# Another order on TensorE and VectorE in the edge pipeline of a graph network layer

## The chip, the cores and the metric

The kernel runs on one core of a Trainium2 chip. The metric is the device time of one execution in microseconds, here the median of three runs. A profile of one more execution shows where the time goes.

## The reference

`x` has 50,000 nodes of 64 features. There are 50,000 edges, sorted by their target `dst`; `src` is any node. Cut to what matters:

```python
msg = relu(x[src] + edge_attr) + EPS
m = segment_max(msg, dst)                    # per node and feature
e = exp(msg - m[dst])
alpha = e / segment_sum(e, dst)[dst]
agg = segment_sum(alpha * msg, dst)          # N x 64
h = relu(layer_norm((agg + x) @ W1.T + b1, g1, be1)) @ W2.T + b2
out = layernorm(x + h)
```

Since the edges are sorted, each segment operation is a running operation along the edges that starts anew where `dst` changes.

## The kernel before

**Edge stage.** The edges are cut in two halves, one on partitions 0 to 63 and one on 64 to 127 (feature by half), and each half in NI = 49 groups of 512 edges. A step handles one group of both halves. Its work is a software pipeline: each engine runs the function `edges` once a slot, and in slot j it does parts of several steps (`slot.step(1)` is step j+1, `slot.step(-2)` is j-2). The first and last slots are unrolled, the others are a loop of RE = 4 slots. Every engine takes its instructions in the order in which they are written; semaphores tie the engines together.

For one step the parts are, with the line of each:

- POOL (L495) issues 8 gathers of 128 rows each, `x[src]` into `x_src`, in a ring of 4: the gathers of step j wait until `e_sum` of step j-4 is done (L487). SP loads `edge_attr` into `e_sum` (L426) and stores finished rows to `seg_rows` (L432).
- VectorE adds the two (L776, `e_summed`). TensorE turns the sum in four 128x128 transposes into `msg_ps` (L933, `turned`).
- VectorE runs the max scan (L704, `maxed`). TensorE makes the difference of neighbouring maxima in PSUM (L890, L892 and L894, `drop_made`); ScalarE takes its exponential (L1022) and that of message minus maximum (`below`, L732; L1025).
- VectorE weighs the messages (L713) and runs the two sum scans (L721, L738). ScalarE makes the reciprocal (L1031, L1033).
- VectorE multiplies (L749, `quot`, `divided`). TensorE spreads a mask into PSUM (L904) and turns `quot` back (L908). VectorE multiplies the mask by the late quotients (L756) and holds the result along the segment with a scan (L764, `held`). TensorE turns that back (L911); ScalarE copies both to `row_out` (L1048).
- Beside this TensorE counts edges per node with eight matmuls of one-hot matrices (L918), made by VectorE (`hot_c`, L781) and ScalarE (L1057, L1063), two and three steps ahead. L880 spreads the mask of the step after (`same`), copied by ScalarE (L1018).

In a slot, TensorE goes through L880, L890 to L894, L904, L908, L911, L918, L933, and VectorE through L704, L713, L721, L732, L738, L749, L756, L764, L776, L781.

**Once, near the end,** the counts are summed: `count_up_to` (L656 to L667) and `find_block_starts` (L673 to L679) in VectorE's slot 47, with two small matmuls of TensorE between them (L926, L927), and `find_pair_rows` (L685 to L694) in slot 48.

**Merge and node stage.** When all rows are stored, POOL writes two merged cells (L505), then gathers rows for 98 blocks of 512 nodes (L518); VectorE, TensorE and ScalarE do the two layers and norms (`nodes`).

## Time and profile before

| | us |
|---|---|
| median of 3 runs | 956.03 |
| lowest and highest | 954.58 to 956.97 |
| the profiled execution's own time | 959.65 |
| its span, first to last instruction | 957.9 |
| VectorE busy | 754.1 (79%) |
| TensorE busy | 736.1 (77%) |
| ScalarE busy | 712.4 (74%) |
| POOL busy | 578.1 (60%) |

The shares are averages over two stages that are bound differently. Slices 3 to 23 of the page are the edge stage, slices 26 to 40 the node stage. An engine's wait is shown in brackets behind the instruction it stood before, with the instruction that ended it; "issue" is time in which the profile shows nothing that it waited for.

### The profile page before, as it was taken

The page shows a single profiled execution, that of the slowest core. Times are in us where ns is not written, and L with a number is a line of the kernel's source. Part 1 is how long each engine was busy: PE and PEld are TensorE (multiplying, and loading weights), DVE is VectorE, ACT ScalarE, POOL GpSimd, SP SyncE. Part 2 cuts the span into 40 slices and gives each one's busy share as a digit, 9 for nine tenths or more (in the row PEclk, how much of TensorE's full clock was granted, in tenths as well). Part 3 has the DMA queues.
Part 4 walks back from the last instruction along what each step waited for, and adds up shares of the span by engine and source line. Part 5 has one row for each costly group of instructions (what it writes and reads, how often), then busy time and mean ns, then how long its engine had stood idle before and what let it go on. Part 6 is the DMA issues. An engine that isn't in the chain of part 4 may idle for free.

```text
span 957.9 us, 14310 instructions
## 1 busy us (share of the span) xinstructions
PE 736.1 (77%) x3014; PEld 444.3 (46%) x3014; DVE 754.1 (79%) x1303; ACT 712.4 (74%) x1570; POOL 578.1 (60%) x602
## 2 busy tenths in 40 slices
PE   1577776768777857767677751999999999999996
PEld 1233433334333334333333320666666666666664
DVE  5688778887788887888878881588888888888887
ACT  0576677676776677766677530799999999999997
POOL 7777777777777776677766002755555555555540
PEclk9966677675757587676776665899999999999998
DMA  6334334433344433344334113233333444444431
GB/s 105 49 80 92 92 92 114 102 91 92 90 98 108 99 91 89 95 111 97 90 89 108 44 44 96 80 115 111 112 107 110 115 112 107 110 115 107 112 97 49
DMA packets 157188, 91.42 MB, mean 95 GB/s; under 512 B 71339, under 2 KB 147749, under 8 KB 157157
## 3 DMA queue, kind: packets, MB, share of 16 engines
q1 hardware_dynamic: 131890, 64.54, 24.3%
q0 software_dynamic: 18880, 25.73, 13.6%
q10 hardware_dynamic: 6392, 0.90, 0.7%
q14 instruction: 20, 0.16, 0.1%
q8 instruction: 6, 0.10, 0.0%
HBM read 52.31 MB, written 38.79 MB: 95 GB/s over the span
## 4 chain that ended last, share of the span: by engine, by line
ACT 22%; DVE 12%; issue 11%; PE 10%; DMA 1%; DVEq 1%; ACTq 0%; POOL 0%; SPq 0%; POOLq 0%
ACT below L1091 7%; ACT e_msg L1073 6%; DVE row_out L849 3%; ACT z_sq L1078 3%; ACT o_t L1096 2%; DVE hold L764 2%; PE psum L962 2%; ACT z_log L1101 2%; PE psum L918 2%; PE psum L890 2%; PE psum L911 1%; DVE psum L756 1%; PE psum L933 1%; PE psum L892 1%; DVE state L738 1%
## 5 line engine op out<-in xcount | busy, mean ns | idle before, releaser
L495 POOL DMA_INDIRECT x_src<-in_x_dram,src_idx x368 | 362.3, 985 | 122.9 <-issue 108.6
L518 POOL DMA_INDIRECT log_d<-seg_rows,pair_row x196 | 186.4, 951 | 154.9 <-DVE o_sum L825 107.8
L1057 ACT ACTIVATE off_p<-node_ids,minus_p 128x128 bf16<-128x128 bf16 x392 | 119.2, 388 | 25.8 <-DVE mid_int L613 25.8
L704 DVE TENSOR_TENSOR_SCAN state<-same_bc,state,psum 128x512 f32<-128x512 f32 x49 | 62.8, 1281 | 83.1 <-PE psum L933 83.1
L890 PE MATMUL psum<-state,ident 128*128 128x512 f32 x98 | 86.5, 979 | 46.3 <-DVE state L704 46.3
L962 PE MATMUL psum<-below,mean_w 128*128 128x512 f32 x196 | 110.6, 646 | 10.8 <-ACT below L1091 4.7
L816 DVE SCALAR_TENSOR_TENSOR e_msg<-psum,b_c,e_exp 128x512 f32<-128x512 f32 x98 | 73.6, 751 | 51.1 <-ACT e_exp L1086 51.1
L954 PE MATMUL psum<-w_t,e_msg 128*128 128x64 f32 x784 | 108.3, 281 | 1.7 <-ACT e_msg L1073 1.7
L1048 ACT ACTIVATE row_out<-psum,eps_col 128x1024 f32<-128x1024 f32 x49 | 54.6, 1114 | 71.8 <-PE psum L911 71.8
L911 PE MATMUL psum<-ident,hold 128*128 128x128 f32 x196 | 46.9, 384 | 72.8 <-DVE hold L764 72.8
L970 PE MATMUL psum<-o_t,w_t 128*128 128x256 f32 x392 | 101.7, 382 | 0.5 <-ACT o_t L1096 0.5
L1022 ACT ACTIVATE psum<-psum 128x512 f32<-128x512 f32 x49 | 28.5, 582 | 98.5 <-PE psum L894 98.5
L954 PEld LDWEIGHTS psum<-w_t,e_msg 128*128 128x128 f32 x784 | 94.9, 191 | 13.5 <-ACT e_msg L1073 1.9
L970 PEld LDWEIGHTS psum<-o_t,w_t 128*128 128x128 f32 x392 | 75.1, 192 | 52.6 <-issue 46.6
L1073 ACT ACTIVATE e_msg<-e_msg,vecs 128x512 f32<-128x512 f32 x98 | 78.5, 801 | 2.5 <-issue 2.1
L918 PE MATMUL psum<-hot_c,hot_p 128*128 128x196 bf16 x392 | 70.3, 353 | 8.9 <-DVE hot_c L781 8.9
L892 PE MATMUL psum<-state,minus_ident 128*128 128x512 f32 x98 | 75.6, 869 | 0.0
L911 PEld LDWEIGHTS psum<-ident,hold 128*128 128x128 f32 x196 | 29.5, 187 | 85.9 <-DVE hold L764 85.9
L1091 ACT ACTIVATE below<-psum,b_c 128x512 f32<-128x512 f32 x98 | 65.7, 670 | 2.2 <-PE psum L970 2.2
L1084 ACT ACTIVATE e_exp<-psum,eps_col 128x512 f32<-128x512 f32 x98 | 65.4, 667 | 1.8 <-PE psum L962 1.8
L764 DVE TENSOR_TENSOR_SCAN hold<-same_bc,hold,psum 128x512 f32<-128x512 f32 x48 | 61.4, 1280 | 4.5 <-DVE psum L756 1.7
L1086 ACT ACTIVATE e_exp<-e_exp 128x512 f32<-128x512 f32 x98 | 61.8, 631 | 3.1
(172 smaller groups left out, 1437.7 us busy)
## 6 DMA issues: line engine op xcount, KB each, us to landing
seg_rows<-row_out SPq DMA_DIRECT2D x98, 256.0 KB, 2.9
x_src<-in_x_dram SPq DMA_DIRECT2D x97, 128.0 KB
out_dram<-row_out SPq DMA_DIRECT2D x97, 128.0 KB, 1.8
e_sum<-in_edge_attr_dram SPq DMA_DIRECT2D x91, 128.0 KB, 2.5
x_src<-in_x_dram,src_idx POOLq DMA_INDIRECT x368, 2.5
log_d<-seg_rows,pair_row POOLq DMA_INDIRECT x196, 2.6
e_sum<-in_edge_attr_dram ACTq DMA_DIRECT2D x6, 128.0 KB, 4.1
x_src<-in_x_dram,src_slot POOLq DMA_INDIRECT x24, 2.9
```

What stands on the lines that cost most here:

```text
L495: nc.gpsimd.indirect_dma_start(out=x_src[:, slot, k, half, :], out_offset=None, in_=x, in_offset=bass.IndirectOffsetOnAxis(ap=which, axis= ...
L518: nc.gpsimd.indirect_dma_start(out=agg[:, j % 4, 2 * q:2 * q + 2, :].rearrange("p k c -> p (k c)"), out_offset=None, in_=seg_rows[0:NO_ROW ...
L890: t.matmul(drop_ps[:, s.slot % 2, :], ident[:, :], state[:, 0, late(s.slot)], start=True, stop=False, skip_group_check=True)
L892: t.matmul(drop_ps[:, s.slot % 2, :], minus_ident[:, :], state[:, 0, now(s.slot)], start=False, stop=False, skip_group_check=True)
L911: ins = t.transpose(back_ps[:, 0, k * P:(k + 1) * P], hold[:, q.slot % 2, k * P:(k + 1) * P], ident[:, :])
L918: ins = t.matmul(count_ps, hot_p[:, h.slot % 2, n, :], hot_c[:, h.slot % 2, n // 2, :, n % 2], start=(h.known and h.j == 0 and n == 0), st ...
L954: ins = t.matmul(y_ps[:, s.slot % 2, k * C:(k + 1) * C], h_n[:, s.slot % 2, k % 2, k // 2, :], w2_t[:, :], start=False, stop=(k == G - 1), ...
L962: t.matmul(var_ps, mean_w[:, :], sq[:, s.slot % 2].rearrange("p r n -> p (r n)"), start=True, stop=True).then_inc(var_made, 1)
L970: ins = t.matmul(h_ps[:, s.slot % 4, half, :], w1_t[:, half, :], o_t[:, s.slot % 2].rearrange("p q n -> p (q n)"), start=True, stop=True)
L1057: ins = a.activation(off_p[:, 2 * k + half, :], node_ids[:, :], ACT.Abs, bias=minus_p[:, bass.ds(h.j * G + k, 1), half])
L1073: a.activation(hv, hv, ACT.Relu, bias=vecs[:, 2:3], scale=vecs[:, 1:2]).then_inc(h_relu, 1)
L1091: a.activation(sq[:, s.slot % 2], h_ps[:, s.slot % 4], ACT.Square, bias=b1_c[:, 0:1]).then_inc(sq_made, 1)
```

## The change

TensorE turns the sums of the next step (before L933, now L923) between the transposes of the quotients and those of the held rows, instead of after the counts. VectorE adds the next step's rows (before L776, now L765) ahead of the hold scan (before L764, now L772) instead of behind it. `count_up_to` moves with the addition; `find_block_starts` stays behind the hold scan; `find_pair_rows` moves from behind the max scan of slot 48 to behind its hold scan. ScalarE takes the exponential of `below` ahead of that of the difference. No instruction is added or removed, and no wait is changed. The new file has other line numbers from L704 on; the sections up to the prediction use those of before unless they say "now".

```diff
--- before.py
+++ after.py
@@ -704,8 +704,6 @@
                     v.tensor_tensor_scan(state[:, 0, now(s.slot)], same_bc[:, s.slot, :], msg_ps[:, s.slot % 2, :],
                                          state[:, 0, 0:1] if s.known and s.j == 0 else state[:, 0, end_of(s.slot)],
                                          ALU.mult, ALU.max).then_inc(maxed, 1)
-                if s and s.known and s.j == NI - 1:
-                    find_pair_rows()
                 r = slot.step(-1)
                 if r:
                     dve.wait_ge(e_made, r.j + 1)
@@ -756,6 +754,16 @@
                     v.tensor_tensor(back_ps[:, 0, :], back_ps[:, 0, :], quot[:, late(q.slot)], ALU.mult).then_inc(starts_made, 1)
                     if q.slot == RE - 1 and not (q.known and q.j == NI - 1):
                         v.tensor_copy(quot[:, 0:1], quot[:, RE * GROUP:]).then_inc(quot_carried, 1)
+                n = slot.step(1)
+                if n and n.known and n.j == NI - 1:
+
+                    count_up_to()
+                if n:
+                    dve.wait_ge(gathered[n.slot], 128 * n.turn + 128)
+
+                    dve.wait_ge(attr_here[n.slot], 32 * n.turn + (48 if n.known and n.j == NI - 1 else 32))
+                    v.tensor_tensor(e_sum[:, n.slot], e_sum[:, n.slot], x_src[:, n.slot], ALU.add).then_inc(e_summed, 1)
+                if q:
                     first_hold = q.known and q.j == 0
                     wait(dve, turned_back, q.j - 1)
                     dve.wait_ge(starts_made, q.j + 1)
@@ -764,16 +772,11 @@
                     v.tensor_tensor_scan(hold[:, q.slot % 2, :], same_bc[:, q.slot, :], back_ps[:, 0, :],
                                          0.0 if first_hold else hold[:, 1 - q.slot % 2, GROUP - 1:GROUP],
                                          ALU.mult, ALU.add).then_inc(held, 1)
-                n = slot.step(1)
                 if n and n.known and n.j == NI - 1:
 
-                    count_up_to()
                     find_block_starts()
-                if n:
-                    dve.wait_ge(gathered[n.slot], 128 * n.turn + 128)
-
-                    dve.wait_ge(attr_here[n.slot], 32 * n.turn + (48 if n.known and n.j == NI - 1 else 32))
-                    v.tensor_tensor(e_sum[:, n.slot], e_sum[:, n.slot], x_src[:, n.slot], ALU.add).then_inc(e_summed, 1)
+                if s and s.known and s.j == NI - 1:
+                    find_pair_rows()
                 h = slot.step(3)
                 if h:
 
@@ -906,6 +909,21 @@
                     pe.wait_ge(divided, q.j + 1)
                     for k in range(G):
                         t.transpose(back_ps[:, 1, k * P:(k + 1) * P], quot[:, now(q.slot)][:, k * P:(k + 1) * P], ident[:, :])
+                s = slot.step(1)
+                if s and s.known and s.j == NI - 1:
+
+                    pe.wait_ge(p_dve, SUMS_MADE)
+                    t.matmul(below_ps, before_w[:, :], upto[:, :, 1], start=True, stop=True)
+                    t.matmul(total_ps, ones[:, :], upto[:, :, 1], start=True, stop=True).then_inc(p_pe, 1)
+                if s:
+                    pe.wait_ge(e_summed, s.j + 1)
+
+                    wait(pe, weighed, s.j - 1)
+                    for k in range(G):
+                        ins = t.transpose(msg_ps[:, s.slot % 2, k * P:(k + 1) * P],
+                                          e_sum[:, s.slot, k].rearrange("p h c -> p (h c)"), ident[:, :])
+                    ins.then_inc(turned, 1)
+                if q:
                     pe.wait_ge(held, q.j + 1)
                     for k in range(G):
                         ins = t.transpose(back_ps[:, 0, k * P:(k + 1) * P], hold[:, q.slot % 2, k * P:(k + 1) * P], ident[:, :])
@@ -919,20 +937,6 @@
                                        start=(h.known and h.j == 0 and n == 0),
                                        stop=(h.known and h.j == NI - 1 and n == 2 * G - 1), skip_group_check=True)
                     ins.then_inc(counted, 1)
-                s = slot.step(1)
-                if s and s.known and s.j == NI - 1:
-
-                    pe.wait_ge(p_dve, SUMS_MADE)
-                    t.matmul(below_ps, before_w[:, :], upto[:, :, 1], start=True, stop=True)
-                    t.matmul(total_ps, ones[:, :], upto[:, :, 1], start=True, stop=True).then_inc(p_pe, 1)
-                if s:
-                    pe.wait_ge(e_summed, s.j + 1)
-
-                    wait(pe, weighed, s.j - 1)
-                    for k in range(G):
-                        ins = t.transpose(msg_ps[:, s.slot % 2, k * P:(k + 1) * P],
-                                          e_sum[:, s.slot, k].rearrange("p h c -> p (h c)"), ident[:, :])
-                    ins.then_inc(turned, 1)
 
             pipeline(pe, edges, NI, RE, 2, 2)
 
@@ -1018,11 +1022,11 @@
                     a.activation(same_bc[:, s.slot, :], same_ps, ACT.Copy).then_inc(same_copied, 1)
                 s = slot.step(0)
                 if s:
-                    act.wait_ge(drop_made, s.j + 1)
-                    a.activation(c_ps[:, s.slot % 2, :], drop_ps[:, s.slot % 2, :], ACT.Exp).then_inc(c_made, 1)
                     act.wait_ge(below_made, s.j + 1)
                     wait(act, a_made, s.j - 1)
                     a.activation(e_exp[:, s.slot % 2, :], below[:, s.slot % 2, :], ACT.Exp).then_inc(e_made, 1)
+                    act.wait_ge(drop_made, s.j + 1)
+                    a.activation(c_ps[:, s.slot % 2, :], drop_ps[:, s.slot % 2, :], ACT.Exp).then_inc(c_made, 1)
                 r = slot.step(-1)
                 if r:
```

How the instructions stand on TensorE in one slot of the loop, from the difference (L890) on. L890 and L892 make it from the maxima (`state`), L904 spreads a mask, L908 turns `quot`, L911 turns `hold`, L918 counts, L933 turns `e_sum`, L880 spreads the next mask. Before:

```order
L904 MATMUL psum<-masks,pick 128x512
L908 MATMUL psum<-ident,quot 128x128 [waits divided]
L908 MATMUL psum<-ident,quot 128x128 x3
L911 MATMUL psum<-ident,hold 128x128 [waits held]
L911 MATMUL psum<-ident,hold 128x128 x3
L918 MATMUL psum<-hot_c,hot_p 128x196 [waits hot_c_made,hot_p_made]
L918 MATMUL psum<-hot_c,hot_p 128x196 x7
L933 MATMUL psum<-ident,e_sum 128x128 [waits weighed,e_summed]
L933 MATMUL psum<-ident,e_sum 128x128 x3
L880 MATMUL psum<-masks,pick 128x512
L890 MATMUL psum<-state,ident 128x512 [waits a_made,maxed]
```

Now:

```order
L907 MATMUL psum<-masks,pick 128x512
L911 MATMUL psum<-ident,quot 128x128 [waits divided]
L911 MATMUL psum<-ident,quot 128x128 x3
L923 MATMUL psum<-ident,e_sum 128x128 [waits weighed,e_summed]
L923 MATMUL psum<-ident,e_sum 128x128 x3
L929 MATMUL psum<-ident,hold 128x128 [waits held]
L929 MATMUL psum<-ident,hold 128x128 x3
L936 MATMUL psum<-hot_c,hot_p 128x196 [waits hot_c_made,hot_p_made]
L936 MATMUL psum<-hot_c,hot_p 128x196 x7
L883 MATMUL psum<-masks,pick 128x512
L893 MATMUL psum<-state,ident 128x512 [waits a_made,maxed]
```

The turn of `e_sum` moved ahead of the wait for `held`; the transposes of `hold`, the counts and the mask now stand between it and the next difference.

VectorE in slot 47, where the counts are summed, before:

```order
L756 TENSOR_TENSOR psum<-psum,quot 128x512 [waits divided,partner_spread]
L764 SCALAR_TENSOR_TENSOR hold<-same_bc,hold,psum 128x512 [waits held,starts_made,turned_back]
L656 TENSOR_SCALAR codes<-psum 128x196 [waits counted]
L667 TENSOR_TENSOR upto<-upto 128x98 [waits p_dve]
L673 COPY block_n<-psum 128x98 [waits p_pe]
L679 TENSOR_TENSOR block<-block,psum 128x98 [waits p_dve]
L776 TENSOR_TENSOR e_sum<-e_sum,x_src 128x512 [waits attr_here0,gathered0]
L704 SCALAR_TENSOR_TENSOR state<-same_bc,state,psum 128x512 [waits drop_made,snapped,same_copied,turned]
```

Now (the instructions between L656 and L667 and between L673 and L679 are the same and are left out in both):

```order
L754 TENSOR_TENSOR psum<-psum,quot 128x512 [waits divided,partner_spread]
L656 TENSOR_SCALAR codes<-psum 128x196 [waits counted]
L667 TENSOR_TENSOR upto<-upto 128x98 [waits p_dve]
L765 TENSOR_TENSOR e_sum<-e_sum,x_src 128x512 [waits attr_here0,gathered0]
L772 SCALAR_TENSOR_TENSOR hold<-same_bc,hold,psum 128x512 [waits held,starts_made,turned_back]
L673 COPY block_n<-psum 128x98 [waits p_pe]
L679 TENSOR_TENSOR block<-block,psum 128x98 [waits p_dve]
L704 SCALAR_TENSOR_TENSOR state<-same_bc,state,psum 128x512 [waits drop_made,snapped,same_copied,turned]
```

The addition stands ahead of the hold scan here as in every slot, the first half of the count sums ahead of it, and the second half behind the hold scan.

## Rows read from the trace of the kernel before

**Rows 1.** The page: TensorE clock in 40 slices of 23.9 us, in tenths of 2.4 GHz.
```profile
PEclk9966677675757587676776665899999999999998
```

**Rows 2.** By stretch: from:to, length, busy (x instructions), PEclk, DMA share, GB/s.
```profile
300.00:400.00 100.00, 71.25 (x245) 37.36 (x245) 81.73 (x97) 68.19 (x145) 72.14 (x76) 0.69 0.41 97
308.70:312.90 4.20, 4.20 (x6) 1.22 (x6) 3.99 (x5) 1.62 (x2) 3.19 (x4) 0.50 0.85 213
348.20:351.00 2.80, 2.80 (x15) 2.62 (x16) 1.41 (x2) 1.56 (x3) 1.16 (x2) 0.50 0.08 12
351.10:354.40 3.30, 2.24 (x7) 0.77 (x5) 3.04 (x4) 3.27 (x9) 2.51 (x3) 1.00 0.63 137
```

**Rows 3.** Timeline, VectorE and TensorE, one slot of the edge stage: start us, us, what, [idle before].
```profile
307.28 1.28 DVE L704 TENSOR_TENSOR_SCAN state<-same_bc,state,psum 128x512 f32<-128x512 f32 x1 [1.90 <-PE psum L933]
308.62 2.07 PE L890 MATMUL psum<-state,ident 128*128 128x512 f32 x2 [0.84 <-DVE state L704]
312.73 0.63 PE L904 MATMUL psum<-masks,pick 6*128 x1
313.40 0.70 DVE L756 TENSOR_TENSOR psum<-psum,quot 128x512 f32<-128x512 f32 x1 [0.71 <-PE psum L904]
314.19 1.28 DVE L764 TENSOR_TENSOR_SCAN hold<-same_bc,hold,psum 128x512 f32<-128x512 f32 x1
315.38 0.67 DVE L776 TENSOR_TENSOR e_sum<-e_sum,x_src 128x512 f32<-128x512 f32 x1
315.52 1.12 PE L911 MATMUL psum<-ident,hold 128*128 128x128 f32 x4 [1.12 <-DVE hold L764]
315.97 0.97 DVE L781 TENSOR_TENSOR hot_c<-col_ids,dst_c 128x1568 bf16<-128x1568 bf16 x1
316.43 1.51 PE L918 MATMUL psum<-hot_c,hot_p 128*128 128x196 bf16 x8
318.73 0.60 PE L880 MATMUL psum<-masks,pick 6*128 x1
318.84 1.28 DVE L704 TENSOR_TENSOR_SCAN state<-same_bc,state,psum 128x512 f32<-128x512 f32 x1 [1.90 <-PE psum L933]
```

**Rows 4.** The same view in two other slots: the difference; turns to mask.
```profile
162.25 0.66 PE L911 MATMUL psum<-ident,hold 128*128 128x128 f32 x4 [1.57 <-DVE hold L764]
163.97 0.38 PE L880 MATMUL psum<-masks,pick 6*128 x1
...
352.70 1.12 PE L890 MATMUL psum<-state,ident 128*128 128x512 f32 x2 [1.06 <-DVE state L704]
354.84 0.38 PE L904 MATMUL psum<-masks,pick 6*128 x1
```

**Rows 5.** Timeline of POOL: first gathers of steps 3 and 30, and a longer one.
```profile
37.38 1.43 POOL L495 DMA_INDIRECT x_src<-in_x_dram,src_idx  x1 [0.30 <-issue]
...
315.60 1.27 POOL L495 DMA_INDIRECT x_src<-in_x_dram,src_idx  x1 [0.30 <-issue]
317.18 0.94 POOL L495 DMA_INDIRECT x_src<-in_x_dram,src_idx  x1 [0.30 <-issue]
```

**Rows 6.** Line L495 by itself: waits for e_sum (us, times); issue to landing.
```profile
  DVE e_sum L776: 14.0, 17
DMA to landing us min/median/max: 2.4/2.5/3.7
```

**Rows 7.** Timeline of VectorE: scan 2, then slot 47 and scan 48.
```profile
53.70 1.28 DVE L704 TENSOR_TENSOR_SCAN state<-same_bc,state,psum 128x512 f32<-128x512 f32 x1
...
552.42 0.34 DVE L656 TENSOR_SCALAR codes<-psum 128x196 int32<-128x196 f32 x1
555.41 0.26 DVE L673 COPY block_n<-psum 128x98 f32<-128x98 f32 x1 [1.26 <-PE psum L927]
556.58 0.68 DVE L776 TENSOR_TENSOR e_sum<-e_sum,x_src 128x512 f32<-128x512 f32 x1
558.47 1.28 DVE L704 TENSOR_TENSOR_SCAN state<-same_bc,state,psum 128x512 f32<-128x512 f32 x1 [1.21 <-PE psum L933]
```

## The prediction

> **What bounds the kernel now.** I read the page first: the clock line [rows 1] parts the run into an edge stage (slices 3 to 23, mean clock well under full) and a node stage at full clock. The change touches only the first. There, by stretch [rows 2], no engine is full: of 100 us VectorE is busy 81.7, POOL 72.1, TensorE 71.3, ScalarE 68.2. So a chain of waits through several engines sets the step, and the timeline of one slot [rows 3] shows it. The max scan starts at 307.28 and again at 318.84, 11.56 us later. Each time VectorE stood 1.90 us before it, for the turn of `e_sum` (L933). That turn stands on TensorE behind the held rows (L911, from 315.52) and the counts (L918), and they stand behind the hold scan (L764). Behind the scan come the difference (L890 to L894) and the mask (L904, to 313.36), for which L756 waits 0.71 us, and then the hold scan again. The circle is closed.
>
> From scan 2 at 53.70 to scan 48 at 558.47 [rows 7] it is 46 intervals of 10.97 us on average, the last with the count sums in it.
>
> **POOL is the second thing to see.** The first gather of step 3 starts at 37.38, that of step 30 at 317.18 [rows 5], and between them POOL never waits: 279.80 / 27 = 10.36 us per step of 8 gathers. Most last 0.94 us with 0.30 between. A few are stretched, as 1.27 at 315.60, which ends at 316.87 while L781 runs (315.97 to 316.94). Over the whole stage POOL waited for `e_sum` only 14.0 us, 17 times [rows 6]. So POOL is 0.5 us a step faster than the circle and no more.
>
> **The change, step by step.**
>
> *The turn moves ahead of the hold.* Its input comes 1.2 us earlier relative to the hold, and it no longer waits for 911 and 918. The 1.90 us before the scan go. What is late next depends on TensorE's clock.
>
> *TensorE's circle at 1.2 GHz*, from the difference of one slot to that of the next, by [rows 3]: difference and mask 308.62 to 313.36, 4.74; to L756 0.04; L756 to the hold scan 0.79 plus the addition put between, 0.59 (the spacing of L776 and L781), 1.38; hold scan 1.28; to L911 0.05; held rows and counts 315.52 to 317.94, 2.42; mask L880 0.60. Sum 10.51 us. Before it was 11.56: the turn (about 0.8 of it visible) and the scan with its wait (1.34 + 0.1) left the circle, the addition (0.59) and the uncovered mask (0.60) came in.
>
> *With the clock at 2.4 GHz* in the difference it takes 2.52 instead of 4.74 (352.70 to 355.22), and held rows to mask 2.10 instead of 3.02 (162.25 to 164.35) [rows 4]. Then VectorE sets the pace: scan to L756 without its 0.71 wait is 5.41, then 1.38, 1.19, and 0.97 for L781, 8.95 us. The clock is a mix: 0.69 over 100 us [rows 2]. In the timeline, of the 47 differences from scan 2 on, 10 ran wholly low (4.74, as 308.62), 15 wholly high (2.5, as 352.70) and 22 changed in between (about 4.2). By that mix: (10 x 10.51 + 22 x 9.97 + 15 x 8.95) / 47 = 9.76 us a step. I take 9.8 as an estimate.
>
> *So POOL becomes the bound.* 9.8 is less than POOL's 10.36. POOL's lead at step 3 is some 10 us: its last gather starts about 9 after 37.38 and lands 2.5 later, near 50 with a stretch or two, and the addition comes 8 after scan 2, near 61. It is used up after 10 / 0.56 = 18 steps. From then on the addition waits for gathers, and the last steps come when POOL delivers them.
>
> The sum: the first gather of step 48 would start at 37.38 + 45 x 10.36 = 503.6, its eighth 8.9 later at 512.5, landed 2.5 us after issue [rows 6], 515.0. Then addition 0.59, hold scan 1.20, `find_block_starts` 1.17 (555.41 to 556.58 [rows 7]), 0.2 for waits: scan 48 at 518.2 instead of 558.47. That is 40.3 us less. Everything behind scan 48 stays as long as it was: the four instructions of `find_pair_rows` go from one side of seven others of VectorE to the other in an unbroken row.
>
> *The count sums.* The first half (552.42 to about 554.2) and TensorE's two small matmuls move ahead of a wait for gathers that lasts anyway: nothing. If that cover were missing, 1.8 us. The second half is in the sum.
>
> *ScalarE's swap*: nothing. ScalarE is busy 68 of 100 us, some 3 us a slot are free, and both results are used a slot later. If that slack were gone, the one that comes second would be late by the other's length, bounded by its share of the busy time, well under 1 us.
>
> *SP and POOL's own lists* are the same. With the turn earlier in the slot SP's next load goes earlier; loads are three steps ahead and need nothing.
>
> *The unknown: POOL when VectorE waits on it.* The phase between L781 and the gathers is then fixed. The bounds: never stretched, 8 x (0.94 + 0.30) = 9.9, say 10.0; one gather held for a whole L781 every step, 0.97 more, 10.97. From landing 2.5, addition 0.59 and hold 1.19, L781 would start 4.3 after the eighth gather's start, when the fourth next is 0.7 us away: a small stretch or a medium one, 10.2 to 10.55. I take the average of the free run, 10.36. Over the 27 or so locked steps the bounds are worth -10 and +16 us.
>
> The Trainium skill, SBUF — State Buffer, section "Who interferes with whom", says that a VectorE instruction with two SBUF inputs contends with a GpSimd instruction that reads SBUF, and that the one that comes second is blocked for the whole instruction. By that the addition (two SBUF inputs) would stretch gathers too, and now at a place of its own, one more stretch of about 0.3 a step: 10.66, and scan 48 at 532, worth 27 us and not 40. The trace speaks against it: the gather of 315.60 started inside the addition (315.38 to 316.05); held until 316.05 and then 0.94 long it would have ended at 316.99, and it ended at 316.87 [rows 3, 5]. So the sum goes without it.
>
> In total 959.65 - 40.3 = 919.4 for the profiled execution. Its own time is 3.6 over the median of the three, so the forecast is **916 us**. Differences under about 0.3% (3 us) can't be told from none.
>
> **The rivals.**
>
> *TensorE paces, at the low clock.* Each step is 10.5, up to 10.8 if registers and waits, now hidden by 0.84 us of idle time before L890, show between L880 and L890. Scan 48 is then at 53.70 + 46 x 10.5 + 2 = 538.7 (10.8: 552.5), a time of 936 (950). For it: POOL's margin is only 0.56, and denser work is not itself a higher clock. Against it: in 348.2 to 351.0 TensorE, at 0.50, did nothing but turns and counts without a gap, and 351.1 to 354.4 was at 1.00 [rows 2], though the stretch before was just these; now turns, counts, mask and difference stand in one row of 8 us. The Trainium skill, TensorE: Matmul & The Clock Gate, Part 4, says that a transpose doesn't count as busy for the clock; by that the two turns add nothing, and this rival, 936, is what it gives.
>
> *POOL is stretched more*, by L781, the addition or L749 each at its own phase: 10.6 to 10.9 a step in the locked part, 923 to 931.
>
> *Slower.* Held rows, counts and mask now stand between the hold scan and the difference with nothing to cover them; before, 0.84 us of idle time before L890 did. If every hand-over there (hold to L911, L911 to L918, L918 to L880, L880 to L890) costs 0.2 to 0.3 more at the low clock than the overlapping rows show, the step is 11.3, scan 48 is at 53.70 + 46 x 11.3 + 2 = 575.5, and the time is 973. It decides from a step of 10.93 on. For it: L933 to scan needed such a hand-over too. Against it: [rows 3] has all but the last of them in it.
>
> *Nothing happens*: the wait for `e_sum` (now ahead of hold) moves all of the circle back by as much as the turn gains. The 0.71 us before L756 would then grow. By the sum above only 0.59 of 1.9 comes back. About 955.
>
> **How the numbers follow.** Forecast (POOL paces from mid-stage, 906 to 925): 0.72. TensorE paces wholly or for the most part (925 to 950): 0.15. More stretch (923 to 931): 0.07. No change: 0.03. Slower: 0.03. The range 906 to 932 holds the forecast, the stretch and the better third of TensorE's case, a little over 8 in 10. Faster 0.94, same 0.03, slower 0.03.
>
> **What the changed profile would show.** POOL: no waits for `e_sum` at all, gathers from 5 us to about 513 without a pause. VectorE: the idle time has gone from the max scan to the addition (now L765), released by the gather's DMA, in the second half of the stage, and is nil or before L754 in the first. Steps of 9 to 10.5 us up to about step 20, then 10.2 to 10.6. TensorE's clock over 100 us at 0.7 or more. The stretch from scan 48 to the first `o_sum` as long as before. I'd be wrong if POOL still waits in the last third (TensorE paces), if the idle time is before the max scan, or if gathers are stretched twice a step.

## The result and the profile after

| | before | after |
|---|---|---|
| median of 4 runs, us | 956.5 | 943.93 |
| lowest and highest | 954.58 to 959.89 | 941.77 to 944.44 |
| the profiled execution's own time | 959.65 | 943.75 |
| scan 48 starts at | 558.47 | 541.46 |

The ratio is 0.9861 (95% interval 0.9828 to 0.9893). The change is faster, by 12.6 us of the medians, a little over 1%; the forecast was 40 us, 4%. 943.93 lies outside the range 906 to 932. In the profiled executions scan 48 comes 17.0 us earlier, but 23.3 later than the forecast's 518.2, and everything behind it takes 1.1 us more than before (400.5 and 399.4 from scan 48 to the end of the span). Of the 28 us by which the forecast missed, 23.3 thus lie in the edge stage and 1.1 behind it. The other 3.6 are what the forecast took off because the profiled execution of before was that much over its median; after's is not (943.75 against 943.93).

On the page of after, the clock line (against [rows 1]) and the chain that ended last, by engine and by line:

```profile
PEclk9978777776776777677778755999999999999998
...
POOL 44%; ACT 22%; issue 21%; DVE 6%; PE 4%; DMA 2%; DVEq 0%; ACTq 0%; POOLq 0%; SPq 0%
POOL x_src L495 43%; ACT below L1095 7%; ACT e_msg L1077 6%; DVE row_out L852 4%; ACT z_sq L1082 3%; ACT o_t L1100 2%; PE psum L966 2%; ACT z_log L1105 2%; ACT e_exp L1088 1%; DMA seg_rows<-mrg,cut_at 1%; DVE hold L772 1%; PE psum L974 0%; 
```

POOL holds 44% of the chain, nearly all of it as gathers of the edge stage. What VectorE waited for in 400 us of that stage:

```profile
engine line waited for: us in total, times, longest us
DVE e_sum L765 <- DMA x_src<-in_x_dram,src_idx: 57.9, 37, 3.0
DVE psum L754 <- PE psum L907: 15.6, 18, 1.2
```

and POOL, from 5 to 520 us, in the same view:

```profile
POOL x_src L495 <- issue: 115.5, 379, 0.3
POOL x_src L495 <- DMA src_slot<-in_src_dram: 1.7, 1, 1.7
```

The twelve gathers behind 520 us, up to 534.8, have nothing but "issue" before them either. POOL never waits for `e_sum` any more (14.0 us before, [rows 6]), and VectorE stands no more before the max scan but before the addition, for the DMA of the gathers. So POOL sets the pace, as forecast. But it is slower than forecast. The gathers in 400 us of the stage, as a group (count, busy us, mean ns of one):

```profile
L495 POOL DMA_INDIRECT x_src<-in_x_dram,src_idx x296 | 311.2, 1051 | 90.2 <-issue 90.2
```

296 gathers in 400 us are 10.81 us for 8. From step 3 to step 48 the mean is 10.86, where the forecast took 10.36. The timeline of one slot, VectorE and POOL with the rows of TensorE and ScalarE left out, shows where it goes:

```profile
168.47 0.67 DVE L747 TENSOR_TENSOR quot<-state,log_d 128x512 f32<-128x512 f32 x1
168.69 1.26 POOL L495 DMA_INDIRECT x_src<-in_x_dram,src_idx  x1 [0.30 <-issue]
...
170.01 0.70 DVE L754 TENSOR_TENSOR psum<-psum,quot 128x512 f32<-128x512 f32 x1 [0.88 <-PE psum L907]
170.25 0.94 POOL L495 DMA_INDIRECT x_src<-in_x_dram,src_idx  x1 [0.30 <-issue]
...
171.43 0.69 DVE L765 TENSOR_TENSOR e_sum<-e_sum,x_src 128x512 f32<-128x512 f32 x1 [0.65 <-DMA x_src<-in_x_dram,src_idx]
171.50 1.43 POOL L495 DMA_INDIRECT x_src<-in_x_dram,src_idx  x1 [0.30 <-issue]
...
172.03 1.27 DVE L772 TENSOR_TENSOR_SCAN hold<-same_bc,hold,psum 128x512 f32<-128x512 f32 x1
...
173.22 0.95 DVE L784 TENSOR_TENSOR hot_c<-col_ids,dst_c 128x1568 bf16<-128x1568 bf16 x1
173.24 1.75 POOL L495 DMA_INDIRECT x_src<-in_x_dram,src_idx  x1 [0.30 <-issue]
```

The gathers of 168.69, 171.50 and 173.24 last 1.26, 1.43 and 1.75 us; the one of 170.25 lasts 0.94. The three long ones began while VectorE ran L747 (`quot`), L765 (the addition) or L784 (`hot_c`). These have two inputs in SBUF. Take the end of each and add 0.82: 168.47 + 0.67 + 0.82 = 169.96 (the gather ends at 169.95); 171.43 + 0.69 + 0.82 = 172.94 (172.93); 173.22 + 0.95 + 0.82 = 174.99 (174.99). The gather of 170.25 ran under L754, which has an input in PSUM, and was not touched. It is so in the whole trace. From step 3 on, 45 gathers began well inside `quot`, 12 inside the addition and 34 inside `hot_c` (0.05 us or more behind the start, and 0.13 or more ahead of the end), and each lasted over 1.08. In the same way 142 began inside VectorE's other instructions, and none lasted over 0.96.

**The rule as these traces show it:** a gather that begins inside such an instruction is held until that instruction ends, and ends 0.82 us after it (one that begins in its last 0.12 us has its normal 0.94). The same holds in the trace of before: 18 gathers began 0.09 to 0.49 us after the start of L776, and each ended 0.80 to 0.82 us after its end. The one that the prediction used as a counterexample is among them: 316.05 + 0.82 = 316.87 [rows 3, 5].

The Trainium skill, SBUF — State Buffer, section "Who interferes with whom", has this rule: "A DVE instruction with two SBUF inputs contends with a GpSimd instruction that reads SBUF", and the one that is second is blocked and not slowed. The traces agree for a gather that comes second, for all three instructions, float and bf16. For VectorE as the second they show a short block only. Ten gathers of after began up to 0.045 us behind the addition's start and ran free, and those additions took 0.72 to 0.77 us instead of 0.69. Where the gather began 0.03 us or more ahead, the addition took its 0.68 to 0.69, though the gather ran on beside it.

I sum what each gather lasts over its normal 0.94 us and put it to the instruction that ended 0.82 us before it. From step 3 on, in us (number of gathers):

| | before | after |
|---|---|---|
| held by `hot_c` | 7.9 (14) | 18.2 (47) |
| held by `quot` | 2.3 (8) | 15.2 (45) |
| held by the addition | 4.9 (18) | 5.7 (13) |
| sum | 15.1 | 39.1 |

Before, POOL ran past VectorE at a drifting phase and was hit now and then. Now VectorE waits for POOL each step, so the phase stands still, and `quot` and `hot_c` each hit one gather in nearly every step.

**How much they hit is decided at one place.** In after, the addition starts 1.57 us (mean of 36) after the end of the step's eighth gather, because it waits for that gather to land. POOL begins the second gather of the next step at 0.30 + 1.25 = 1.55. The two nearly coincide. In the slot of 171.43 the gather comes 0.07 us after the addition, is held (1.43), and the next one begins with L784 and is held for all of it (1.75). The other outcome, same rows:

```profile
311.43 0.94 POOL L495 DMA_INDIRECT x_src<-in_x_dram,src_idx  x1 [0.30 <-issue]
311.45 0.71 DVE L765 TENSOR_TENSOR e_sum<-e_sum,x_src 128x512 f32<-128x512 f32 x1 [0.80 <-DMA x_src<-in_x_dram,src_idx]
...
312.68 0.94 POOL L495 DMA_INDIRECT x_src<-in_x_dram,src_idx  x1 [0.30 <-issue]
313.27 0.94 DVE L784 TENSOR_TENSOR hot_c<-col_ids,dst_c 128x1568 bf16<-128x1568 bf16 x1
...
313.93 1.11 POOL L495 DMA_INDIRECT x_src<-in_x_dram,src_idx  x1 [0.30 <-issue]
```

Here the gather is 0.02 us ahead and runs free, and L784 stretches one by 0.17 only. So steps come in two lengths: of the 41 intervals from scan 5 to scan 46, 30 are 10.3 to 10.8 and 11 are 11.6 to 11.9. Both can be summed from the parts. Eight gathers that nothing holds take 8 x 1.25 = 9.98 (0.944 + 0.303 each); `quot` adds 0.33; then either `hot_c` adds 0.16, 10.47, or the addition adds 0.50 and `hot_c` 0.81, 11.62. The few steps ahead of that, where POOL still had its lead, ran at 9.3, 8.8 and 8.8.

The count sums, VectorE in slot 47 (answers to [rows 7]):

```profile
536.36 0.35 DVE L656 TENSOR_SCALAR codes<-psum 128x196 int32<-128x196 f32 x1
...
537.85 0.26 DVE L667 TENSOR_TENSOR upto<-upto 128x98 f32<-128x98 f32 x1
538.51 0.69 DVE L765 TENSOR_TENSOR e_sum<-e_sum,x_src 128x512 f32<-128x512 f32 x1 [0.40 <-DMA x_src<-in_x_dram,src_idx]
539.12 1.27 DVE L772 TENSOR_TENSOR_SCAN hold<-same_bc,hold,psum 128x512 f32<-128x512 f32 x1
540.31 0.24 DVE L673 COPY block_n<-psum 128x98 f32<-128x98 f32 x1
...
541.28 0.26 DVE L679 TENSOR_TENSOR block<-block,psum 128x98 f32<-128x98 f32 x1
541.46 1.28 DVE L704 TENSOR_TENSOR_SCAN state<-same_bc,state,psum 128x512 f32<-128x512 f32 x1
```

The first half runs ahead of a wait of 0.40 us for gathers and is hidden. From the addition to scan 48 it is 2.95 us, as summed.

### The profile page after: what moved, and what is told of

The parts are those of the page before. It is cut to its first block, busy times and chain, and to the rows that moved or that the text cites. A ratio compares the mean times of both kernels' runs of the same rounds, so it can differ in the third digit from the quotient of the medians.

```text
span 942.0 us, 14310 instructions
## 1 busy us (share of the span) xinstructions
PE 723.4 (77%) x3014; PEld 435.4 (46%) x3014; DVE 750.1 (80%) x1303; ACT 709.9 (75%) x1570; POOL 601.9 (64%) x602
## 3 DMA queue, kind: packets, MB, share of 16 engines
q0 software_dynamic: 18880, 25.73, 13.9%
## 4 chain that ended last, share of the span: by engine, by line
POOL 44%; ACT 22%; issue 21%; DVE 6%; PE 4%; DMA 2%; DVEq 0%; ACTq 0%; POOLq 0%; SPq 0%
POOL x_src L495 43%; ACT below L1095 7%; ACT e_msg L1077 6%; DVE row_out L852 4%; ACT z_sq L1082 3%; ACT o_t L1100 2%; PE psum L966 2%; ACT z_log L1105 2%; ACT e_exp L1088 1%; DMA seg_rows<-mrg,cut_at 1%; DVE hold L772 1%; PE psum L974 0%; DVE z_var L844 0%; DMA x_src<-in_x_dram,src_idx 0%; ACTq L82 0%
## 5 line engine op out<-in xcount | busy, mean ns | idle before, releaser
L495 POOL DMA_INDIRECT x_src<-in_x_dram,src_idx x368 | 386.5, 1050 | 112.2 <-issue 112.2
L923 PE MATMUL psum<-ident,e_sum 128*128 128x128 f32 x196 | 43.2, 359 | 107.3 <-DVE e_sum L765 107.3
L765 DVE TENSOR_TENSOR e_sum<-e_sum,x_src 128x512 f32<-128x512 f32 x49 | 34.5, 704 | 65.9 <-DMA x_src<-in_x_dram,src_idx 65.9
L923 PEld LDWEIGHTS psum<-ident,e_sum 128*128 128x128 f32 x196 | 27.2, 176 | 119.2 <-DVE e_sum L765 89.6
L895 PE MATMUL psum<-state,minus_ident 128*128 128x512 f32 x98 | 64.3, 746 | 0.0
L929 PE MATMUL psum<-ident,hold 128*128 128x128 f32 x196 | 51.5, 414 | 16.5 <-DVE hold L772 15.2
L704 DVE TENSOR_TENSOR_SCAN state<-same_bc,state,psum 128x512 f32<-128x512 f32 x49 | 62.4, 1274 | 1.4 <-PE psum L923 1.4
```

The costliest lines, as they stand in the source:

```text
L495: nc.gpsimd.indirect_dma_start(out=x_src[:, slot, k, half, :], out_offset=None, in_=x, in_offset=bass.IndirectOffsetOnAxis(ap=which, axis= ...
L923: ins = t.transpose(msg_ps[:, s.slot % 2, k * P:(k + 1) * P], e_sum[:, s.slot, k].rearrange("p h c -> p (h c)"), ident[:, :])
```

## The experiments

**Theory 1:** POOL sets the pace and its gathers are held by VectorE instructions with two SBUF inputs; VectorE's waiting fixes the phase. **Rival 2:** the gathers are long for another reason (the engine's or the DMA's load), and VectorE's instructions only stand beside them. **Rival 3:** POOL isn't the bound at all; the circle through TensorE is.

Line numbers differ from kernel to kernel by a few; the names are the same. Diffs are against the changed kernel unless said. "POOL's step" is the mean over steps 3 to 48, "holds" the sum as in the table above. The kernel before was run beside each group of runs: medians 953.7 to 957.1.

**The chips.** 1 to 4 ran on one chip, 5 to 8 on a second, 9 to 12 on a third, 13 to 16 on a fourth, and the traces fall into two groups. In after, 13, 14 and 16 the addition starts 1.56 to 1.59 us after the end of the step's eighth gather (mean of steps 12 to 47). In 2, 3, 4, 7, 8, 10, 11 and 12 it is 1.47 to 1.50. (In 9 and 15 the gathers have long landed, 5 and 6 have a fill in between, and 1 has half the gathers.) The queue of the gathers differs in the same way. On the pages of after and of 11 (packets, MB, share of the 16 engines' span):

```profile
q0 software_dynamic: 18880, 25.73, 13.9%
q0 software_dynamic: 18880, 25.73, 11.6%
```

In us of the span these are 131 and 111. With all gathers in, it is 129 to 135 in before, after and 13 to 16, and 111 to 113 in every run on the other three chips. Call the two groups 1.57 and 1.49. The holds turn on hundredths of a microsecond, as shown above, so a run is to be compared within its group. The unedited change ran in the group 1.57 alone (943.93, and 940.05 in 13). In the other group the nearest to it is 11, the change without ScalarE's swap: 959.16 us, POOL's step 11.20, holds 27.2 (`hot_c`), 12.5 (addition) and 15.5 (`quot`), 55.2 in all. That the swap makes no difference beyond the noise is shown on the fourth chip only (13 and 14).

**1. Half the gathers.** SP loads the second half's rows as one block instead of POOL by four gathers. The rows are then those of other nodes, which leaves out the second half's gather.

```diff
+                    if not (s.known and s.j < EARLY):
+                        sp.dma_start(x_src[:, s.slot, :, 1, :], edge_rows(x, 0, s.j)).then_inc(near_here[s.slot], 16)
...
-                    for half in range(2):
+                    for half in range(2 if j < EARLY else 1):
```

> The changed kernel, but from step 3 on only the four gathers of the first half are made; the rows of the second half come as one contiguous load on SP's queue (so half of the messages are of other nodes than the reference's). Theory 1 (POOL paces the changed kernel: 10.86 us a step over steps 3 to 47, of which 9.98 are 8 undisturbed gathers and the rest are gathers held by VectorE's instructions with two SBUF inputs): POOL needs about 5.3 us a step, so the waits of the addition for gathers go, the steps fall to the circle through VectorE and TensorE, 9.0 to 10.0 us (8.8 was seen in slots 3 to 5 of the changed kernel), scan 48 comes near 470 to 510, and the time is 870 to 915. Rival (TensorE's circle paces and the DMA wait is only where the slack shows): no change of the time beyond 3 us. Rival (landing time or DMA load): a few us only.

Measured: 874.17 us, one run. What POOL waited for in 400 us:

```profile
POOL x_src L498 <- DVE e_sum L769: 163.7, 37, 5.3
```

POOL now has time (163.7 us of waiting). The steps are 8.8 to 10.0 us, 9.16 on average from scan 5 to scan 47, and scan 48 is at 471.9. The granted clock over 100 to 500 us was 0.78, against 0.73 in after. Rival 3 falls: without POOL's eight gathers the circle is 1.7 us shorter than the step of after (10.82 over the same scans but the last).

**2 to 4. One holder less.** 2 writes the reciprocal to PSUM, so `quot` has one SBUF input. 3 moves `hot_c` from behind the hold scan to behind `quot`, away from the addition. 4 does both.

```diff
-                    v.tensor_tensor(quot[:, now(q.slot)], state[:, 2, now(q.slot)], log_d[:, q.slot % 2, :],
+                    v.tensor_tensor(quot[:, now(q.slot)], state[:, 2, now(q.slot)], back_ps[:, 1, :],
...
-                    act.wait_ge(log_made, r.j + 1)
-                    a.activation(log_d[:, r.slot % 2, :], log_d[:, r.slot % 2, :], ACT.Exp, scale=-1.0).then_inc(inv_made, 1)
...
+                if r:
+                    act.wait_ge(log_made, r.j + 1)
+                    wait(act, rows_made, r.j)
+                    a.activation(back_ps[:, 1, :], log_d[:, r.slot % 2, :], ACT.Exp, scale=-1.0).then_inc(inv_made, 1)
```

> The changed kernel with ScalarE's reciprocal written to a PSUM bank that is free then (behind the copy of the rows), so that VectorE's quotient (L747) has one SBUF input and one in PSUM. Theory 1: the gather that starts about 0.2 us into L747 in nearly every step, 1.27 to 1.34 us long instead of 0.94, falls back to 0.94; 0.33 us a step less over some 42 steps, 14 us, so about 930 where the changed kernel has 944 (ratio to before 0.972). The other two stretches (L765, L784) stay: steps of 10.15 and 11.3 instead of 10.5 and 11.6. Rival 2 (any VectorE instruction, or DMA load, stretches gathers): the gather there stays 1.27, time 944.

> The changed kernel with VectorE's one-hot columns (L784) moved from behind the hold scan to between the quotient (L747) and L754, where VectorE waited 0.9 us for TensorE in half the slots. Theory 1: L784 there follows L747 without a gap, the gather held by L747 is held no second time, and the gather that L784 stretched by 0.16 or 0.81 is free: steps 10.3 and 10.8 instead of 10.5 and 11.6, about 15 to 18 us less, 926 to 929. If the gather held by L747 is held on through L784 (0.9 more in each step), POOL's step is 11.2 and the time is 958 or so. Rival 2: POOL's sum of stretches is the same, 944.

> Both edits of a2 and a3 together. Theory 1: 9.98 us a step, and 10.45 where the addition starts just ahead of a gather; 28 to 34 us under the changed kernel, 910 to 916, if the circle through TensorE keeps below 10 us; if it does not, 916 to 922 with waits of POOL for e_sum back in the profile. Rival 2: 944.

| | median us | ratio (95%) | scan 48 | POOL's step | holds: `hot_c`, addition, `quot` |
|---|---|---|---|---|---|
| 2 | 942.04 | 0.9864 (0.9822 to 0.9906) | 542.5 | 10.88 | 26.8, 13.1, 0 |
| 3 | 940.51 | 0.9866 (0.9814 to 0.9919) | 537.2 | 10.74 | 6.8, 13.0, 8.6 (and 5.7 by `quot` and `hot_c` together) |
| 4 | 924.79 | 0.9692 (0.9655 to 0.973) | 522.2 | 10.43 | 9.5, 10.1, 0 |

In 2 `quot` holds nothing, as the theory says, and yet the time is that of after, where 930 was expected. Two slots of 2, VectorE and POOL:

```profile
254.10 0.69 DVE L765 TENSOR_TENSOR e_sum<-e_sum,x_src 128x512 f32<-128x512 f32 x1 [1.11 <-DMA x_src<-in_x_dram,src_idx]
254.19 1.42 POOL L495 DMA_INDIRECT x_src<-in_x_dram,src_idx  x1 [0.30 <-issue]
...
255.90 0.95 DVE L784 TENSOR_TENSOR hot_c<-col_ids,dst_c 128x1568 bf16<-128x1568 bf16 x1
255.91 1.75 POOL L495 DMA_INDIRECT x_src<-in_x_dram,src_idx  x1 [0.30 <-issue]
...
261.50 0.66 DVE L747 TENSOR_TENSOR quot<-state,psum 128x512 f32<-128x512 f32 x1
261.73 0.95 POOL L495 DMA_INDIRECT x_src<-in_x_dram,src_idx  x1 [0.30 <-issue]
```

`quot` (261.50, from `psum`) leaves the gather of 261.73 at 0.95. The addition at 254.10 and `hot_c` at 255.90 hold one gather each, in 29 and 47 places. Beside after (5.7 and 18.2 us) it looks as if the saved 15 us had come back as longer holds. Beside 11, of the same group of chips, they did not come back: the two hold as much there (12.5 and 27.2) as in 2 (13.1 and 26.8), only `quot`'s 15.5 are gone, and the time is 17 us less (942.04 against 959.16). In the same way 3 is 19 us under 11 and 4 is 34 us under it. Expected of them were 14 (2), 15 to 18 (3) and 28 to 34 (4, the better case). So each cure was worth about what was expected, and the times expected missed, since they were counted from 944. This rests on 11 in place of the unedited change, which was not run on these chips.

In 3 `hot_c` stands right behind `quot`. Five gathers began in `quot` and were held on through `hot_c`, to 0.82 behind its end; they last 2.0 to 2.1 us and make the 5.7 of the table. The expectation had named this case, for every step; it came in 5 of 45.

**5, 6. A later addition.** A fill of 0.22 us between the wait and the addition, alone (5) and with both cures (6), to let the second gather go ahead.

```diff
+        nudge = sb("nudge", [P, 193])
...
+                    v.memset(nudge[:, :], 0.0)
                     v.tensor_tensor(e_sum[:, n.slot], e_sum[:, n.slot], x_src[:, n.slot], ALU.add).then_inc(e_summed, 1)
```

> The changed kernel with a short fill of a scratch tile (128x193, about 0.2 us, no input in SBUF) between VectorE's wait for the gathers and its addition. In the changed kernel the last gather of a step lands just when POOL starts the second gather of the next step; where that gather starts 0.05 to 0.2 us after the addition's start it is held (1.35 to 1.44 us), where it starts earlier it is not, and the hold decides which gather meets L784. Theory 1: with the fill the addition always starts behind the gather, so no gather is held by the addition (13 were, 5.7 us), the steps of 11.6 us disappear, all are 10.5 to 10.75, and the time is 5 to 12 us under the changed kernel, 932 to 939, although VectorE does more. If only the sum of VectorE's work counts (rival 2), it is 944 or up to 9 us more.

> The kernel of a4 with the same fill. Theory 1: its 23 gathers held by the addition (10.1 us) become none, the steps fall from 10.43 towards 10.0 to 10.2, and the time from 925 to 914 to 919; it is less than that if the circle through TensorE (8.6 to 9.9 us in the slots of a4 in which POOL does not pace) plus 0.2 comes up to it. Rival 2: no gain, 925 to 930.

Measured: 5 is 951.43 (0.9952, 0.992 to 0.9985), slower than after and 8 us under 11; 6 is 924.35 (0.9667, 0.961 to 0.9725), no better than 4. Both miss the time expected. One slot of 5:

```profile
358.73 0.22 DVE L766 MEMSET nudge<- 128x193 f32 x1 [2.75 <-DMA x_src<-in_x_dram,src_idx]
358.81 1.49 POOL L496 DMA_INDIRECT x_src<-in_x_dram,src_idx  x1 [0.30 <-issue]
358.87 0.63 DVE L767 TENSOR_TENSOR e_sum<-e_sum,x_src 128x512 f32<-128x512 f32 x1
```

The gather of 358.81 starts 0.06 us before the addition (358.87) and is held all the same, to 0.80 behind its end. In after none of the 22 that started up to 0.2 us before the addition was held; in 5 it happened to 21, up to 0.16 ahead of it. The start from which a gather is held lies 0.04 behind the addition's start in after and 0.12 to 0.16 ahead of it in 5, where the fill's own start is (0.14 ahead). So the moment from which a gather is held went with the fill's start and not with the addition's. That the addition claims its inputs while the fill ahead of it still runs is my reading of these rows; no run shows it by itself. The addition was to hold none and holds 29 gathers, 13.9 us, as in 11 (30, 12.5): the remedy fails in what it was made for. `hot_c`'s holds are 20.4 us, against 27.2 in 11 and 18.2 in after. Whether the fill is worth anything stays open, since 6 gained nothing on 4.

**7, 8. One instruction more, with two SBUF inputs or with one.** Behind `below` each slot adds two constants of SBUF (7), or a constant and the messages in PSUM (8), of the same shape and, by the rows, the same duration.

```diff
+                    v.tensor_tensor(spare[:, :, :], ones[:, :].rearrange("p (a c) -> p a c", a=1).broadcast_to((P, 4, P)),
+                                    ramp[:, :].rearrange("p (a c) -> p a c", a=1).broadcast_to((P, 4, P)), ALU.add)
```

In 8 the third line is `msg_ps[:, s.slot % 2, :].rearrange("p (a c) -> p a c", a=4), ALU.add)`.

> The changed kernel with one more VectorE instruction a slot behind L730: the sum of two constant tiles in SBUF into a scratch tile, 128x512, about 0.67 us. VectorE has 1.3 us a step free, so by itself it costs nothing. Theory 1: it holds a gather of its own wherever one starts inside it (about half a slot's chance, up to 0.6 us each), so the sum of the stretches in steps 3 to 48 is higher than in b4 by 5 to 20 us and so is the time. Its own shift of L747 by 0.6 us may take away or add that hold in both kernels alike. Rival 2 (any VectorE work stretches gathers): b3 and b4 agree.

> As b3, but the second input of the added instruction lies in PSUM; same place, same length. Theory 1: no gather is held by it; stretches 5 to 20 us less in sum than in b3. Rival 2: same as b3.

Measured, one run each: 987.19 and 944.94 us, holds 82.5 and 40.6. The gathers of 7 as a group in 400 us, and one slot:

```profile
L496 POOL DMA_INDIRECT x_src<-in_x_dram,src_idx x272 | 317.1, 1166 | 82.9 <-issue 82.9
```

```profile
305.31 0.68 DVE L733 TENSOR_TENSOR spare<-ones,ramp 128x512 f32<-128x512 f32 x1
305.47 1.34 POOL L496 DMA_INDIRECT x_src<-in_x_dram,src_idx  x1 [0.30 <-issue]
...
307.10 0.67 DVE L750 TENSOR_TENSOR quot<-state,log_d 128x512 f32<-128x512 f32 x1
307.11 1.47 POOL L496 DMA_INDIRECT x_src<-in_x_dram,src_idx  x1 [0.30 <-issue]
```

and the same of 8:

```profile
L496 POOL DMA_INDIRECT x_src<-in_x_dram,src_idx x294 | 310.8, 1057 | 89.6 <-issue 89.6
```

```profile
304.33 0.68 DVE L733 TENSOR_TENSOR spare<-ones,psum 128x512 f32<-128x512 f32 x1
304.48 0.94 POOL L496 DMA_INDIRECT x_src<-in_x_dram,src_idx  x1 [0.30 <-issue]
```

The gather that starts inside the spare addition lasts 1.34 in one (305.31 + 0.68 + 0.82 = 306.81 = 305.47 + 1.34) and 0.94 in the other. It is so in the whole of both traces: in run 7, 47 gathers began well inside the added instruction and 45 of them lasted over 0.98 us, up to 1.41; in run 8 it was 46, and none lasted over 0.95. The times differ by 42.3 us and the holds by 41.9. Single runs can carry this: the ten executions of 5 lie within 11.2 us of each other. VectorE, DMA and ScalarE have the same work in both, on one chip: rival 2 falls. The difference is larger than the 5 to 20 us expected. 18.6 us of the 82.5 are held by the added instruction itself and 24.3 by `quot`, which in 8, moved by 0.6 us, holds nothing; the addition and `hot_c` hold 39.7 and 40.6. So 8 has the holds of 2 and about its time, and the added work costs nothing by itself: VectorE has the 0.6 us to spare where it waits for gathers.

**9, 10. Each part alone.** Against the kernel before: 9 has the new order on VectorE only (TensorE turns behind the counts), 10 on TensorE only. In both ScalarE is as before. The core of 10:

```diff
+                if s:
+                    pe.wait_ge(e_summed, s.j + 1)
...
+                    ins.then_inc(turned, 1)
+                if q:
                     pe.wait_ge(held, q.j + 1)
...
-                if s:
-                    pe.wait_ge(e_summed, s.j + 1)
...
-                    ins.then_inc(turned, 1)
```

> The kernel before with VectorE's part of the change alone (addition and first half of the count sums ahead of the hold scan, pair rows behind it); TensorE and ScalarE as before. Theory 1: the turn still stands behind held rows and counts, and the addition (0.59 us) has gone into the circle, so each step is 0.5 to 0.6 us longer than before, POOL does not pace (its waits for e_sum grow), and the time is 955 + 25 = 970 to 985. Rival (the VectorE order is what brought the gain): 940 to 950.

> The kernel before with TensorE's part alone: the turn ahead of the held rows, while VectorE still adds behind the hold scan. The held rows then wait for the turn: circle at 1.2 GHz 4.74 + 0.04 + 0.79 + 1.28 + 0.59 + 0.05 + 1.1 + 2.42 + 0.60 = 11.6 us, as before (11.56), and 9.3 us where the difference ran at 2.4 GHz (before 10.9). Theory 1: steps 10.4 to 11.0 on average, POOL and the circle about even, time 940 to 958. If both parts are needed for any gain: 955 or more.

Measured: 9 is 981.75 (1.0249, 1.0197 to 1.0301), with steps of 11.4 and 84.6 us of waiting before the max scan for TensorE in 400 us. 10 is 929.75 (0.9702, 0.9644 to 0.976), **faster than the whole change** and than expected (940 to 958). 9 came as expected. In 10:

```profile
311.20 0.69 DVE L776 TENSOR_TENSOR e_sum<-e_sum,x_src 128x512 f32<-128x512 f32 x1
311.26 1.45 POOL L495 DMA_INDIRECT x_src<-in_x_dram,src_idx  x1 [0.30 <-issue]
311.81 0.97 DVE L781 TENSOR_TENSOR hot_c<-col_ids,dst_c 128x1568 bf16<-128x1568 bf16 x1
...
313.02 0.95 POOL L495 DMA_INDIRECT x_src<-in_x_dram,src_idx  x1 [0.30 <-issue]
```

The gather of 311.26 is held by the addition to 312.71. `hot_c` follows the addition at once (311.81 to 312.78), so when the next gather begins, at 313.02, it is over. Two holders in a row hit one gather here; with the hold scan of 1.2 us between them, as in after, they hit two. 10 and 11 ran on one chip and differ by VectorE's part alone. The addition holds 30 gathers in both (12.7 and 12.5 us), `hot_c` 4.6 us in 10 and 27.2 in 11, and `quot` 7.4 and 15.5. POOL's step is 10.52 against 11.20. The part on TensorE thus brings all of the gain. VectorE's part costs 25 us alone and 29 beside the other on that chip (929.75 and 959.16); against after, by the ratios (0.9702 and 0.9861), it is 15.

**11 to 14. ScalarE's swap and the count sums.** 11 is the change with ScalarE's exponentials in the old order; 12 has `count_up_to` behind the hold scan.

```diff
+                    act.wait_ge(drop_made, s.j + 1)
+                    a.activation(c_ps[:, s.slot % 2, :], drop_ps[:, s.slot % 2, :], ACT.Exp).then_inc(c_made, 1)
                     act.wait_ge(below_made, s.j + 1)
...
-                    act.wait_ge(drop_made, s.j + 1)
-                    a.activation(c_ps[:, s.slot % 2, :], drop_ps[:, s.slot % 2, :], ACT.Exp).then_inc(c_made, 1)
```

> The changed kernel with ScalarE's two exponentials in the order of before. Theory 1: ScalarE has slack of more than 1 us a step, so the time is that of the changed kernel, 944 within 3 us (ratio to before 0.984 to 0.990). Rival (the swap feeds L711 and the late step): 948 or more.

> The changed kernel with the first half of the count sums behind the hold scan again, right ahead of the second half. Theory 1: it lies behind the last landing instead of under the wait for it: from the addition of slot 47 to scan 48 it is 1.8 us (first half) and about 1.2 us (TensorE's two small matmuls) longer than the 3.0 us of the changed kernel; the time is 3 us more, which one run can't show but the timeline can.

Measured on one chip: 11 is 959.16 (1.0018, 0.9989 to 1.0048, 10 runs), 12 is 960.15 (one run). 11 was off by 15 us. From the addition to scan 48 it is 5.97 us in 12 and 2.94 in 11, so the count sums without cover cost 3.0, as expected; the 15 us that 11 has too aren't theirs. In both, the addition starts 1.49 to 1.50 us after the eighth gather's end instead of 1.57, and holds the second gather of the next step in 21 and 20 of 36 steps instead of 8. At 1.15 us for each, as above, that is 14 to 15 us. It may come from the swap or from the chip. For the chip speak 2, 3, 4, 7 and 8: they have the swap, and on two other chips the addition starts after 1.47 to 1.50 in them too. The unedited change (13) and 11 again (14) were run side by side on the fourth chip:

> The changed kernel, unedited, on the same chip as the three runs below. Theory 1a (the sum of the holds depends on a race of some 0.05 us between a landing and a gather's start, which falls differently from chip to chip; the addition started 1.57 us after the eighth gather's end in the first profile and 1.50 in c3 and c4, whatever their edit): the time of the unedited kernel varies from 944 to 960 by the chip, with the step of POOL at 10.86 to 11.2 us and the holds at 39 to 55 us, and here it agrees with d2. Theory 1b (the exchanged exponentials are worth 15 us): 944, and 959 for d2.

> The kernel of c3 beside the changed kernel on one chip. Theory 1a: the same time as d1 within 3 us. Theory 1b: 15 us more than d1.

Measured: 940.05 (0.9852, 0.9798 to 0.9906) and 943.97 (0.9878, 0.9808 to 0.9947), with 1.56 and 1.57 us, and 6 and 9 holds of 36. The intervals overlap: the swap is worth nothing that these runs can tell. The same kernel (11 and 14) took 959 on one chip and 944 on another, where the kernel before took 957.1 and 955.2. The unedited change was not run on the first of these chips, nor on the two others of its group; that it would be as slow there, with nothing gained on before, is argued from the 1.49 us and not shown.

**15, 16. What is left when the holders are cured.** TensorE's part alone with the reciprocal in PSUM (16), and with `hot_c` early as well (15).

> The kernel before with TensorE's part alone (c2), the reciprocal in PSUM (a2) and the one-hot columns between quotient and L756 (a3). Theory 1: of c2's 24.7 us of held gathers the quotient's 7.4 go, and the addition and L781 no longer follow one another; 10.2 to 10.4 us a step for POOL, 915 to 925.

> As c2 with the reciprocal in PSUM alone; the addition directly ahead of L781. Theory 1: the quotient's holds (7.4 us) go and, where the addition has held a gather, the next one starts behind L781; 10.35 us a step, 920 to 926, a few us under c2's 930.

Measured: 15 is 920.15 (0.9636, 0.9605 to 0.9667), 16 is 920.43 (0.9634, 0.9602 to 0.9665), holds 11.6 and 13.3. Both beat the kernel before by 35 us and the change by about 20 on the same chip. In 15 POOL's gathers as a group, and VectorE's largest wait:

```profile
L495 POOL DMA_INDIRECT x_src<-in_x_dram,src_idx x313 | 304.5, 973 | 95.4 <-issue 95.4
```

```profile
DVE state L704 <- PE psum L920: 45.1, 40, 1.5
```

VectorE doesn't wait for a gather at all there, and waits for the turn again: its steps are 10.0 us from scan 5 to scan 47, POOL's 10.25, and POOL has not used up its lead by the end. In 16 POOL still sets the pace (23.1 us of waiting for gathers in 400). Circle and POOL are level. By these rows POOL freed further would bring nothing, which is the likely reason why 15 and 16 tie; no run shows it by itself.

Where POOL paces, the sum of holds orders the time, on all the chips: 13.3 (920), 18.6 and 19.6 (924), 24.7 (930), 34.2 to 39.9 (940 to 944), 40.6 (945), 47.6 (951), 51.9 and 55.2 (960), 82.5 (987). Where the circle paces it doesn't: 9 (49.1, 982), 15 (11.6, 920) and the kernel before (15.1, 956).

## Why the prediction was wrong

**Right:** the first step. The 1.90 us before the max scan went, no wait took their place on TensorE, and POOL became the bound. The idle time went to the addition, released by the gather's DMA; POOL never waits for `e_sum`. The four instructions of `find_pair_rows`, the first half of the count sums and ScalarE's swap cost nothing; the stretch from addition to scan 48 was 2.95 of 2.96 summed.

**The circle of 9.8** was, if anything, too long: with POOL out of the way the steps were 8.8 to 10.0 (run 1, at a clock of 0.78 where the sum was made for 0.69), and 9.3, 8.8 and 8.8 while POOL was ahead in after. One reading in it is uneven: the 2.10 us of held rows to mask at the high clock still have the turn in them, the 3.02 at the low clock don't. Nothing hangs on the 2.10, since at the high clock the sum goes by VectorE's 8.95. The circle didn't decide: 9.8 and the measured steps are all under POOL's. TensorE's rival (936 to 950) contains the measured time, but not its mechanism: run 1 shows that TensorE could go faster.

**The step that failed** is "I take the average of the free run, 10.36". POOL's step was 10.86; 45 steps of 0.50 are 22.4 us, and scan 48 came 23.3 us behind the forecast 518.2. Over the 9.98 of eight gathers that nothing holds, the free run's average has 0.38 us of holds in it, met at drifting phases. In after it is 39.1 / 45 = 0.87. The prediction said itself that the waiting fixes the phase, and bounded the step by 10.0 and 10.97, but then took an average over all phases for the one that is fixed. It even placed `hot_c` rightly: 4.3 us after the eighth gather's start, "a small stretch", and it is 0.94 + 1.57 + 0.61 + 1.19 = 4.31, with 0.16 of stretch. That is the short step without `quot`. The prediction's own sign of being wrong, "if gathers are stretched twice a step", came true: in 45 steps 45 gathers were held by `quot` and 47 by `hot_c`.

**Behind it stands a wrong reading.** The prediction set aside the rule of the Trainium skill with the gather of 315.60: "held until 316.05 and then 0.94 long it would have ended at 316.99, and it ended at 316.87". But a held gather needs 0.82 from the release, as all 18 of that trace show, and 316.87 is just that; the stretch had been put down to L781. So two terms were missing from the locked step: `quot`, which holds one gather in nearly every step, 15.2 us in all, and was named in a rival but had no price of its own; and the addition, which puts the next gathers on `hot_c` where it holds one, 1.15 us a time. With the rule kept, the prediction's own sum gave 10.66 a step and 27 us, near 929. That is nearer, with the addition alone in it.

The rival "more stretch" (10.6 to 10.9 a step) was the true one. It had a chance of 0.07, and its 931 counted only 27 steps as locked, while in after the steps are POOL's from about the sixth on: scan 2 came at 48.99 and not at 53.70, the next steps took about 9, and POOL's lead was soon used up.

**How far this holds.** 10.86 is the step on the chip of the result; 13 gave 10.76, and 11, without the swap, 11.20 on another chip. By these the size of the failed term differs from chip to chip, and no row of before could have told it.

**The range** ended at 932 because that rival was priced too low and given too little. The bound of 10.97 a step was in it, but over 27 steps (16 us, 916 + 16 = 932) and not over the 42 or so that were locked.

## What to carry to other kernels

When a change takes away the wait that kept two engines apart, their phase becomes fixed, and an average over the free-running time no longer prices how they meet: write out one locked step, with every instruction of each that can hold the other. Before a rule is set aside by one row, check it on all rows of that kind, and ask what a held operation still has to do when it is released. Where one engine issues transfers and VectorE's two-input instructions meet it, give one of their inputs another home, or try them back to back, and count the sum of holds. Where a race of hundredths of a microsecond decides, run the changed kernel itself beside each group of experiments: compared with a run on another chip, a cure of 17 us looked like none.
